# Attention weights times values: one matmul for each head in place of one for each pair of heads

### What is the reference?

```python
bk2, bv2 = (look(bk), look(bv))        # each window's keys/values with the window before: 64 of them
sim = jnp.einsum('bhwie,bhwje->bhwij', bq, bk2) * QK_SCALE
sim = jnp.where(mask, -jnp.finfo(sim.dtype).max, sim)
attn = jax.nn.softmax(sim, -1)
out = jnp.einsum('bhwij,bhwje->bhwie', attn, bv2)
...
x = attn_layer(shift_tokens(x), Wqkv[i], q_scale[i], k_scale[i], Wo[i]) + x
x = ffn_layer(shift_tokens(x), ln_g[i], ln_b[i], W1[i], b1[i], W2[i], b2[i]) + x
```

### What was edited?

The zero blocks of `vpair` go, and with them one of its dimensions. Each matmul becomes two, one for each head: 64 rows of `PT` against 64 rows and 65 columns of `vpair`. The two heads of a pair write into different banks of `b_pv`, where before the four pairs were split over the two banks, and `out_norm` reads them in that order. The clear at the start covers the smaller buffer.

```diff
-        vpair = [sb(f"vpair{i}", [P, NW, 2, PAIRS, DH + 1]) for i in range(2)]
+        vpair = [sb(f"vpair{i}", [P, NW, PAIRS, DH + 1]) for i in range(2)]
...
-                        sp.dma_start(dst[r:r + KEYS, w, s], src[(w - 1) * WIN:(w + 1) * WIN, s]).then_inc(placed, 16)
-                    sp.dma_start(dst[r + WIN:r + KEYS, 0, s], src[0:WIN, s]).then_inc(placed, 16)
+                        sp.dma_start(dst[r:r + KEYS, w], src[(w - 1) * WIN:(w + 1) * WIN, s]).then_inc(placed, 16)
+                    sp.dma_start(dst[r + WIN:r + KEYS, 0], src[0:WIN, s]).then_inc(placed, 16)
...
                 for j in range(4):
                     for w in range(NW):
-                        cols = slice((j % 2) * 2 * (DH + 1), (j % 2 + 1) * 2 * (DH + 1))
-                        mm = pe.matmul(b_pv[:, j // 2, :][w * WIN:(w + 1) * WIN, cols],
-                                       PT[:, hh, j * P + w * WIN:j * P + (w + 1) * WIN],
-                                       vpair[unit % 2][:, w, :, 4 * hh + j, :], start=True, stop=True, skip_group_check=True)
+                        for s in range(2):
+                            rows = slice(DH * s, DH * (s + 1))
+                            mm = pe.matmul(b_pv[w * WIN:(w + 1) * WIN, s, j * (DH + 1):(j + 1) * (DH + 1)],
+                                           PT[rows, hh, j * P + w * WIN:j * P + (w + 1) * WIN],
+                                           vpair[unit % 2][rows, w, 4 * hh + j, :], start=True, stop=True, skip_group_check=True)
                 mm.then_inc(o_full.sem, 1)
...
-                clear(vpair[i], "p w s m d -> p (w s m d)")
+                clear(vpair[i], "p w m d -> p (w m d)")
...
-                o = b_pv[:, :, 0:4 * (DH + 1)].rearrange("p k (j c) -> p k j c", j=4)
+                o = b_pv[:, :, 0:4 * (DH + 1)].rearrange("p s (j c) -> p s j c", j=4)
...
-                dve.tensor_tensor(On[:, hh, :].rearrange("p (k j c) -> p k j c", k=2, j=4), o[:, :, :, 0:DH],
+                dve.tensor_tensor(On[:, hh, :].rearrange("p (j s c) -> p s j c", s=2, j=4), o[:, :, :, 0:DH],
                                   rs[:].unsqueeze(3).broadcast_to([P, 2, 4, DH]), ALU.mult).then_inc(on_done.sem, 1)
```

More of the change, by code:

```diff
@@ L463, in place_v @@
                     for w in range(1, NW):
-                        sp.dma_start(dst[r:r + KEYS, w, s], src[(w - 1) * WIN:(w + 1) * WIN, s]).then_inc(placed, 16)
-                    sp.dma_start(dst[r + WIN:r + KEYS, 0, s], src[0:WIN, s]).then_inc(placed, 16)
+                        sp.dma_start(dst[r:r + KEYS, w], src[(w - 1) * WIN:(w + 1) * WIN, s]).then_inc(placed, 16)
+                    sp.dma_start(dst[r + WIN:r + KEYS, 0], src[0:WIN, s]).then_inc(placed, 16)
                     if t:
-                        sp.dma_start(dst[r:r + WIN, 0, s], Vt[(unit - 1) % 2][P - WIN:P, s]).then_inc(placed, 16)
+                        sp.dma_start(dst[r:r + WIN, 0], Vt[(unit - 1) % 2][P - WIN:P, s]).then_inc(placed, 16)
             sp.wait_ge(zeroed, 2)
```

### What does the profiler show before the change?

How to read it: one execution, slowest core, us unless ns; L and a number is a source line. 1 busy time by engine, 2 the same in 40 slices (tenths; PEclk the granted TensorE clock), 3 DMA queues, 4 the chain that set the end, 5 groups by cost and what they waited for, 6 DMA issues and landing times.

```text
span 462.0 us, 14835 instructions; the slowest of 8 cores (457.9 to 462.0 us)
## 1 busy us (share of the span) xinstructions
PE 436.8 (95%) x5309; PEld 365.1 (79%) x5309; DVE 411.6 (89%) x958; ACT 398.3 (86%) x746; POOL 314.6 (68%) x349
## 2 busy tenths in 40 slices
PE   8696889999999999999999999999999999999974
PEld 7274667877888888888888888888888788888864
DVE  3998899999899999999999999999999999989543
ACT  3854588999899999999999999999999999999941
POOL 2594777886487896497788479768679765765300
PEclk9889799999999999999999999999999999999997
DMA  5504331536232338035237216343314311330300
GB/s 185 169 1 143 81 95 43 135 94 183 44 96 67 111 95 223 16 82 135 77 82 204 64 34 175 82 146 94 90 44 139 96 44 40 95 82 8 89 4 24
DMA packets 22457, 42.85 MB, mean 93 GB/s; under 512 B 4976, under 2 KB 8176, under 8 KB 21744
## 3 DMA queue, kind: packets, MB, share of 16 engines
q1 hardware_dynamic: 22384, 41.90, 32.9%
HBM read 17.65 MB, written 0.26 MB: 39 GB/s over the span
## 4 chain that ended last, share of the span: by engine, by line
PE 81%; DVE 6%; POOL 5%; issue 5%; ACT 2%; DMA 1%; POOLq 0%; DVEq 0%; ACTq 0%
PE b_sim L583 10%; PE b_pv L636 10%; PE b_proj L652 9%; PE b_proj L612 8%; PE b_c L612 5%; PE b_o L612 4%; PE b_o L599 3%; PE b_c L676 3%; PE b_o L601 3%; PE b_o L600 3%; PE b_o L685 3%; PE b_o L676 2%; PE b_proj L599 2%; PE b_proj L601 2%; PE b_proj L600 2%
## 5 line engine op out<-in xcount | busy, mean ns | idle before, releaser
L912 POOL TENSOR_TENSOR qn<-ropec,ropes 128x512 f32<-128x512 f32 x96 | 122.5, 1285 | 6.5 <-DVE ropes L1100 6.3
L917 POOL TENSOR_TENSOR qn<-qn,rinv 128x512 f32<-128x512 f32 x96 | 98.4, 1044 | 9.0 <-DVE rinv L978 8.7
L1106 DVE TENSOR_REDUCE ss<-sq 128x8 f32<-128x512 f32 x96 | 64.4, 675 | 0.4 <-ACT sq L774 0.2
L936 POOL TENSOR_TENSOR xs_lo<-XS,xs_hi 128x128 fp32r<-128x128 f32 x24 | 11.0, 459 | 64.6 <-ACT xs_hi L769 64.5
L583 PE MATMUL b_sim<-kpair,qT 128*32 128x128 f32 x1536 | 51.9, 275 | 1.1 <-issue 0.7
L636 PE MATMUL b_pv<-vpair,PT 128*32 128x130 f32 x1536 | 52.5, 276 | 0.2 <-ACT PT L813 0.2
L862 POOL TENSOR_TENSOR wqkv_lo<-wqkv,wqkv_hi 128x512 fp32r<-128x512 f32 x36 | 46.4, 1292 | 8.7 <-ACT wqkv_hi L734 8.7
L636 PEld LDWEIGHTS b_pv<-vpair,PT 128*32 128x32 f32 x1536 | 39.5, 108 | 12.2 <-issue 12.0
L583 PEld LDWEIGHTS b_sim<-kpair,qT 128*32 128x32 f32 x1536 | 39.8, 109 | 9.4 <-issue 9.4
L652 PE MATMUL b_proj<-OT,wo 128*128 128x128 f32 x384 | 47.0, 276 | 0.1
L652 PEld LDWEIGHTS b_proj<-OT,wo 128*128 128x128 f32 x384 | 44.8, 192 | 0.5 <-ACT OT L818 0.4
(11 more groups left out here) (184 smaller groups left out, 1239.9 us busy)
## 6 DMA issues: line engine op xcount, KB each, us to landing
vpair<-Vt SPq DMA_DIRECT2D x144, 130.0 KB, 2.5
wqkv<-Wqkv SPq DMA_DIRECT2D x5, 1536.0 KB, 7.0
vpair<-Vt SPq DMA_DIRECT2D x72, 65.0 KB, 2.1
wo<-Wo SPq DMA_DIRECT2D x6, 512.0 KB, 3.9
w<-W SPq DMA_DIRECT2D x6, 341.0 KB, 4.3
wqkv<-Wqkv SPq DMA_DIRECT2D x2, 768.0 KB, 5.3
w<-W SPq DMA_DIRECT2D x6, 192.0 KB, 5.4
Pr<-w_out SPq DMA_DIRECT2D x1, 512.0 KB, 10.0
```

Of the source, the lines that this page charges most:

```text
L912: pool.tensor_tensor(qn[:, c, :], ropec[:, n, :], ropes[:, n, :], ALU.add).then_inc(rope_added.sem, 1)
L917: pool.tensor_tensor(heads8(qn[:, c, :]), heads8(qn[:, c, :]), rinv[:, 8 * c:8 * c + 8].unsqueeze(2).broadcast_to([P, 8, DH]), ALU.mult).t ...
L1106: dve.tensor_reduce(ss[:, 8 * c:8 * c + 8], heads8(sq[:, c % 2, :]), AX.X, ALU.add).then_inc(summed.sem, 1)
```

### How long did it take before?

| | before |
|---|---|
| time, median of 3 (lowest to highest) | 462.42 us (462.3 to 464.37) |
| the profiled execution: time, span of the slowest core | 463.8 us, 462.0 us |
| TensorE matmuls, weight loads: busy | 436.8 us (95%), 365.1 us (79%) |
| VectorE, ScalarE, GpSimd: busy | 411.6 us (89%), 398.3 us (86%), 314.6 us (68%) |
| granted TensorE clock, mean of the slowest core | 0.979 |

### What happened to the run time?

Change in run time: +1.4%.

The changed kernel takes 469.85 us (median of 4 runs; 469.28 us without the run named below; lowest 468.91) against 462.81 us before: a ratio of 1.014, 95% interval 1.0101 to 1.0178. It is slower, by about 6.5 us, a fifth of what was forecast.

The account below looks back on a forecast made before the run. The prediction took TensorE to bound the kernel where the change acts. 48 steps at 0.74 us more each add 35 us to 462.4 us, about 497 us; it predicted 496 us, range 456 to 512 us.

Parts of the forecast that it names:

- The pace of the step is that of loads and issue, 23 ns a pair, so 32 more pairs cost 0.74 us a step: In each of 48 steps, 32 extra load and matmul pairs at 23 ns add 0.74 us, 35 us in all.
- A shorter or longer step reaches the end almost in full: TensorE, 81% of the chain, waits for almost nothing, so a step's change reaches the end 48 times over.
- The transfers into `vpair` kept their sizes and number: Beside the step, transfers keep their sizes and number; no time was added for them.
- the halved clear at the start: ScalarE's halved clear lies at the start, off the chain; no time was counted for it.
- the time rose at all, as forecast: Whole kernel: slower by over 0.5%, chance 0.7, with 496 us predicted from 462.4 us.
- The prediction's rival, that columns set the pace: Step falls to 1.0 us, or by about 0.4 us if row halves overlap: 443 us; faster by over 0.5%: 0.2.

Follow-up runs that it names:

- the run named below: One of the changed kernel's own runs, with cores of one die at a lower granted clock, left out of every comparison: 495.96 us.

### Why was the prediction wrong?

**The main cause of the measured 6.5 us is TensorE's own code, which the prediction left out.** Twice as many instructions in the step lengthen TensorE's stream from 44 to 55 packets of 16 KB (queue q8). Where a packet is wanted while the next layer's weights fill the DMA engines, TensorE runs out of code and stands: idle for 2.54 us at 314 us and 1.75 us at 248 us on the slowest core; a third stop, 0.35 us at 200 us, falls beside no weight load. These stops lie behind records 5563, 7099 and 9403 of TensorE, multiples of 256 apart, on seven, seven and eight of the eight cores. Five runs show the cause. Cutting the 128-row matmuls in two by columns, with no 64-row matmul left, lost as much (a ratio of 1.0168) and had stops behind the same records. Sixteen matmuls of 64 rows, with code as long as before, had none of the three and took 463 us, where the kernel before took 462.0 us. Moving all code by 128 instructions moved the stops to other steps. With nearly no weights loaded for the last four layers the changed kernel took 462.49 us, while the kernel before did not change by that (462.0 us). So neither the longer code nor the transfers cost the time alone; the two together do. The Trainium skill, page "Runtime: NRT & Kernel Launch", section "Instruction fetch mechanics", says that code is refilled in 16 KiB blocks of 256 instructions through a DMA queue of its own, and that crossing a block is mostly hidden. The trace agrees on the block (0.90 MB in 55 packets, stops 6 and 9 times 256 records apart); "mostly" holds for all but a handful of the 55 blocks, and that handful is the loss.

A long stop can cost more than its length. After the 2.54 us the granted clock fell to half, 1.2 GHz, for 3.4 us; on six of the eight cores it did so at this place. The changed kernel during that and just after it (window, its length, then busy time and records of TensorE's matmuls, its loads, VectorE, ScalarE and GpSimd, granted clock, DMA share, GB/s; the records of the two windows are of different shapes), and the same matmul of a projection in each (start us, us):

```profile
317.90:321.20 3.30, 3.30 (x15) 2.90 (x14) 0.20 (x1) 2.00 (x5) 2.27 (x2) 0.50 0.26 71
322.00:325.40 3.40, 3.40 (x105) 2.92 (x106) 3.33 (x7) 3.33 (x7) 2.52 (x2) 1.00 0.00 0
```

```profile
319.62 0.43 PE b_proj L599
...
324.44 0.24 PE b_proj L599
```

A stop can also cost less: the kernel before stops for 0.8 to 1.6 us at 115 us on three of eight cores, and without the weight transfers, where that stop is gone, its time is 462.0 us as against 462.25 us.

**"The pace of the step is that of loads and issue, 23 ns a pair, so 32 more pairs cost 0.74 us a step": wrong, and in sign.** This was the only term of the sum, 35 us for 48 steps; the step went from 1.09 to 0.86 us. In the changed kernel 64 loads take 0.70 us, (0.70 - 0.106) / 63 = 9.4 ns from one to the next, and the matmuls follow every (0.86 - 0.217) / 63 = 10.2 ns. Even over 128 rows, in the run that cut the matmuls by columns, records of 65 columns follow every (1.19 - 0.220) / 63 = 15.4 ns, against 26 ns for 130. What I read as the cost of an instruction was mostly the columns streamed. The hint was there: scores of 128 columns took 1.08 us, this step of 130 columns 1.09 us. The Trainium skill, page "TensorEngine Tiling (Array Packing)", section "Key Properties", says that different tiles load and multiply in parallel. The trace agrees: in the kernel before four records, one for each group of 32 output partitions, start 6 to 8 ns apart, and the next four some 91 ns later; 23 or 26 ns is only the mean of these.

**"A shorter or longer step reaches the end almost in full": wrong for shorter; for longer no run tests it by itself.** That TensorE made up 81% of the chain did not mean that the other engines had time to spare. A unit (one tile of 128 tokens in one layer) has the step at two places, and at neither did the saving reach the end. The chain of the changed kernel, one unit:

```profile
161.81 0.79 PE b_pv L637 x53
162.61 0.30 PE b_proj L669
162.90 0.64 PE b_proj L612 x4
163.54 0.44 PE b_o L612 x4
163.97 0.57 PE b_c L612 x4
...
166.11 0.79 PE b_pv L637 x53
166.90 0.17 issue
167.07 1.08 PE b_sim L583 x32
```

And the same steps in the kernel before:

```profile
130.22 1.02 PE b_pv L636 x32
131.24 0.26 PE b_proj L668
131.50 0.44 PE b_proj L612 x4
131.94 0.44 PE b_o L612 x4
132.38 0.44 PE b_c L612 x4
...
134.38 1.02 PE b_pv L636 x32
135.41 1.00 PE b_sim L583 x32
```

At the second place the scores follow, still over 128 rows: 1.02 + 1.00 us before, 0.79 + 0.17 + 1.08 us now, which is the same. The 0.17 us is a wait for ScalarE, though the profile calls it "issue". The scores read the keys that ScalarE copies into `kpair`, and their first load starts 0.07 us after that copy ends. The changed kernel, the kernel before, and the run with 16 matmuls of 64 rows in the step, with VectorE's sums of squares and ScalarE's squares halved:

```profile
166.37 0.59 ACT L798 ACTIVATE kpair<-b_c 64x512 f32<-64x512 f32 x1
...
167.04 0.84 PEld L583 LDWEIGHTS b_sim<-kpair,qT 128*32 128x32 f32 x32 [0.30 <-issue]
```

```profile
134.63 0.60 ACT L797 ACTIVATE kpair<-b_c 64x512 f32<-64x512 f32 x1
...
135.30 0.84 PEld L583 LDWEIGHTS b_sim<-kpair,qT 128*32 128x32 f32 x32 [0.16 <-issue]
```

```profile
179.45 0.60 ACT L798 ACTIVATE kpair<-b_c 64x512 f32<-64x512 f32 x1
...
180.11 0.84 PEld L583 LDWEIGHTS b_sim<-kpair,qT 128*32 128x32 f32 x32 [0.37 <-issue]
```

It is so at 19 or 20 of the 21 such places on the slowest core of each of these kernels. The stretch from the start of the step to the first record behind the scores takes 2.03 us before, 2.03 us in the changed kernel and 2.02 us with 16 matmuls of 64 rows (medians), whatever the step itself takes; with ScalarE's squares halved as well its copy comes sooner, and the stretch takes 1.81 us. The section "Key Properties" of the Trainium skill's page on tiling says that a change of tiling mode drains TensorE. No idle time shows it here: at the first place the chain goes from the 64-row step straight to a transpose over 128 rows (161.81 + 0.79 us, then 162.61 us).

At the first place 0.23 us are saved, and the three transposes behind the step give back 0.37 us in this unit: 0.64 and 0.57 us in place of 0.44 us, and 0.30 in place of 0.26 us. The profile puts TensorE's short waits there down to VectorE and GpSimd, whose results come no earlier. Over 20 units the median from the start of the step to the next projection is 2.51 us before and 2.55 us now.

VectorE and ScalarE are busy for 95% of the time here and run at the same pace as TensorE. The runs show it: with the step 0.4 us shorter (0.68 in place of 1.09 us) and none of the three long stops the kernel took 463 us, about as before; with VectorE's sums of squares taken over half the values too, 460.19 us; with ScalarE's squares halved as well, 454.4 us. By how much ScalarE alone holds it was not run.

**What held.** The transfers into `vpair` kept their sizes and number; the changed kernel's chain passes through them for some 5% of the span (SPq 3%, DMA 2%), but it does so too without the weight loads, where no loss is left. No gain from the halved clear at the start shows. That the time rose at all, as forecast, was luck: the step got shorter, and the rise came from the code. The prediction's rival, that columns set the pace, was right about the step and wrong about the end, where it saw 443 us.

### What carries over to other kernels?

Ask of a change that doubles an engine's instructions where its code comes from: a code block wanted in the middle of a weight load can cost more than the arithmetic saved, and where the blocks fall decides which step stands. Compare the time per record with records of fewer columns before calling it an issue cost. When several engines are busy for 95% of a stretch, as here, shortening one can be worth nothing until the others are relieved as well. And look up who writes the input of a step that idles for "issue": here the idle time ended each time with ScalarE's copy.

### What did the runs show of the hardware?

Matmuls of 64 rows and 32 output partitions over 65 fp32 columns followed each other every 10.2 ns, and of 128 rows every 15.4 ns. A packet of 16 KB of code landed 1.3 to 1.8 us before TensorE went on, at each of the three stops, on all cores that have them. With weights moving (DMA engines 89% busy) the packet ahead of the longest stop went out with at most 41 records left on seven of eight cores, without them (48% busy) with 140 or more left. The kernel before has such a stop too, behind record 1979, 14 times 256 before 5563: 1.64 us from record to record on one of the three cores that have it, of which its profile puts 1.37 us down to a wait for GpSimd. A releaser named by the profile can hide a wait for code, as "issue" can hide a wait for another engine: the scores' first load started 0.07 us after ScalarE's copy of the keys in each kernel looked at.
